# Message passes of a graph kernel in pair order, with part of the rows gathered and part picked by one-hot products

## The diff under test

The message passes go over the 728 tiles in pair order, eight to a group. For each group one product with the identity puts the edges' own terms into a PSUM bank; for the tiles that GpSimd gathers (four and three in turn, 319 of 728 a pass) another adds their rows; for the rest two products a tile pick the rows from the table in SBUF by one-hots of the source within its half block, which DVE (lower half) and ACT (upper half) make. ACT takes the relu out of PSUM, and PE sums each tile as before. The edges' own terms, attributes times both layers' weights, are made once near the start on PE and ACT, stored, and scattered by GpSimd into pair order; the destination records lose their attributes (68 numbers to 4). The pair records hold the source in the place of the type. Left out below are semaphores, small tables of offsets and the prologues.

```diff
@@ -70,10 +70,25 @@
 GPP = TILES // GRP
 assert NGC == 2 * GPP and NGC * GC == TP
 META = 4
-REC = META + F
+REC = META
 NQT = 4
 QCOL = [98, 98, 98, 97]
 assert sum(QCOL) == EC
+
+TG = 8
+NTG = -(-EC // TG)
+TH = 4
+NTH = -(-EC // TH)
+TR = 3
+
+MG = 8
+NMG = TP // MG
+MR = 4
+MQ, MREST = NMG // MR, NMG % MR
+LT = -(-TP // P)
+
+FETCH = [4, 3, 4, 3]
+MPICK = MG - min(FETCH)
 MCH = 8
 MT = TILES // MCH
...
             return nc.dram_tensor(name, shape, dt, kind="Internal").ap()
 
         records_p = dram("records_p", (P * TP, MW))
+        terms = dram("terms", (P * EC, 2 * F))
+        records_a = dram("records_a", (P * TP, 2 * F))
+        low_rows = dram("low_rows", (1, TP * P), BF16)
         records_d = dram("records_d", (P * TILES, REC))
         starts = dram("starts", (1, PAIRS))
@@ -239,7 +258,20 @@
         part = hop
         hT, xyT, yT = at(9600, ROWS), at(12800, ROWS), at(4800, ROWS)[0:F]
         r64 = at(1600, NB * F).rearrange("p (b d) -> p b d", b=NB)
-        t64 = at(3200, NB * F).rearrange("p (b d) -> p b d", b=NB)
+        own_ring = at(23000, TR * TG * F).rearrange("p (s c f) -> p s c f", s=TR, c=TG)
+        ownT = at(24536, 2 * TH * P).rearrange("p (s c) -> p s c", s=2)[0:F]
+        own_out = at(25560, TR * TG * HID).rearrange("p (s c f) -> p s c f", s=TR, c=TG)
+        term_ring = at(24000, TR * TG * HID).rearrange("p (s c f) -> p s c f", s=TR, c=TG)
+        message_table = at(9600, (NB + 1) * F).rearrange("p (b d) -> p b d", b=NB + 1)
+        picks = [at(11264 + h * MR * MPICK * P, MR * MPICK * P).rearrange("p (s c) -> p s c", s=MR) for h in range(2)]
+        places = at(16384, MR * MG * P).rearrange("p (s j c) -> p s j c", s=MR, j=MG)
+        edge_ring = at(20480, MR * MG * HID).rearrange("p (s j f) -> p s j f", s=MR, j=MG)
+        low_ring = at(24576, MR * MG * P // 2, BF16).rearrange("p (s c) -> p s c", s=MR)
+        relu_ring = at(26624, MR * MG * F).rearrange("p (s c) -> p s c", s=MR)
+        away = at(28672, 2 * MPICK * P // 2, BF16).rearrange("p (s c) -> p s c", s=2)
+        row_ring = at(29312, MR * max(FETCH) * F).rearrange("p (s c) -> p s c", s=MR)
+        src_at = at(33200, TP, I32)
+        low_out = at(32768, LT * P // 2, BF16)
         adj_ring = at(17920, NCH * CHB * P).rearrange("p (j c) -> p j c", j=NCH)
         rec_ring = at(21120, 2 * KR * REC).rearrange("p (h c r) -> p h c r", h=2, c=KR)
@@ -504,19 +573,6 @@
             sp.wait_ge(x_zeroed, 1)
             sp.dma_start(x[0:LASTN, FULLB, :], a["x"][FULLB * P:NODES, :]).then_inc(x_in, 16)
 
-            attr = a["edge_attr"][0:COLS * P, :].rearrange("(c p) f -> p c f", p=P)
-
-            def load_attr(k):
-                if k >= 2:
-                    wait_quarter(sp, k - 2)
-                n = min(QCOL[k], COLS - Q0[k])
-                sp.dma_start(rec_ring[:, k % 2, 0:n, META:REC], attr[:, Q0[k]:Q0[k] + n, :]).then_inc(attr_in[k % 2], 16)
-                if n < QCOL[k]:
-                    sp.dma_start(rec_ring[0:TAIL, k % 2, n, META:REC], a["edge_attr"][COLS * P:EDGES, :])\
-                        .then_inc(attr_in[k % 2], 16)
-
-            load_attr(0)
-            load_attr(1)
@@ -540,6 +596,35 @@
             for to_, of in loads:
                 sp.dma_start(to_, of).then_inc(weights_in, 16)
 
+
+            own = a["edge_attr"][0:COLS * P, :].rearrange("(c p) f -> p c f", p=P)
+            own_terms = terms.rearrange("(p c) f -> p c f", p=P)
+
+            def fill_terms(t):
+
+                sp.dma_start(term_table[:, t:t + AFILL, :],
+                             zeros[:, :].bitcast(FP32).unsqueeze(1).to_broadcast([P, AFILL, 2 * HID])).then_inc(filled_a, 16)
+
+            sp.wait_ge(zeros_made, 1)
+            def load_own(g):
+                n = min(TG, COLS - g * TG)
+                if g >= TR:
+                    sp.wait_ge(own_turned, min(2 * (g - TR + 1), NTH))
+                sp.dma_start(own_ring[:, g % TR, 0:n, :], own[:, g * TG:g * TG + n, :]).then_inc(own_in[g % TR], 16)
+                if g == NTG - 1:
+                    sp.dma_start(own_ring[0:TAIL, g % TR, n, :], a["edge_attr"][COLS * P:EDGES, :]).then_inc(own_in[g % TR], 16)
+
+            for g in range(TR):
+                load_own(g)
+            for g in range(NTG):
+                n = min(TG, EC - g * TG)
+                sp.wait_ge(own_copied, min(2 * (g + 1), NTH))
+                sp.dma_start(own_terms[:, g * TG:g * TG + n, :], own_out[:, g % TR, 0:n, :]).then_inc(terms_stored[g % TR], 16)
+                if g + TR < NTG:
+                    load_own(g + TR)
+                if g * AFILL < TP // 2:
+                    fill_terms(g * AFILL)
+
             for par in range(2):
                 sp.wait_ge(scattered_p[par], 16 * rows_of_chunks(EC, par))
             sp.dma_start(meta, pair_table).then_inc(meta_in, 16)
@@ -548,8 +633,6 @@
                 sp.wait_ge(a_copied, last_chunk_of(d))
                 o = d % 2 * NS * SB
                 sp.dma_start(adj[d * P:(d + 1) * P, :], stage_a[:, o:o + ROWS]).then_inc(a_stored[d % 2], 16)
-                if d in (12, 22):
-                    load_attr(2 + (d == 22))
 
...
+                    scattered_terms(sp, NTG - 1)
                     wait_counts(sp)
                     sp.wait_ge(acc_done, natural(GATHERS[1]))
                     for r in range(4 * NB):
@@ -584,15 +668,35 @@
                                      stage_c[:, 1, u % SBUFS, 0:c1 - c0].rearrange("p (k c) -> p k c", c=P))\
                             .then_inc(c_stored[1][u % SBUFS], 16)
                 if PASSES[n].get("attr"):
-                    sp.wait_ge(table_made, g + 1)
-                    sp.dma_start(tables[n].rearrange("(p b) d -> p (b d)", p=P), t64.rearrange("p b d -> p (b d)"))\
-                        .then_inc(table_stored, 16)
-                    with sp.Fori(0, ITERS) as i:
-                        for s in range(RING):
-                            sp.wait_ge(summed, i * RING + (GPP * g + s + 1))
-                            sp.dma_start(attr_ring[:, s, :, :],
-                                         edge_table[:, bass.ds(i * (RING * GRP) + s * GRP, GRP), META:REC])\
-                                .then_inc(att_loaded[s], 16)
+                    l = g - 2
+                    if l == 0:
+
+                        sp.wait_ge(low_copied, 1)
+                        for k in range(LT):
+                            m = min(P, TP - k * P)
+                            sp.dma_start(low_rows.rearrange("o (t e) -> (o t) e", e=P)[k * P:k * P + m, :],
+                                         low_out[0:m, k * P:(k + 1) * P]).then_inc(low_stored, 16)
+                        sp.wait_ge(low_stored, 16 * LT)
+                        sp.wait_ge(acc_done, natural(11))
+
+                    def load_group(i, s):
+                        q, _ = turn_of(l, s)
+                        g0 = i * MR + (NMG * l + s + 1)
+                        t0 = i * (MR * MG) + s * MG
+                        sp.wait_ge(picked_lo, g0)
+                        sp.wait_ge(picked_hi, g0)
+                        k = FETCH[s] * P
+                        sp.dma_start(low_ring[:, q, k:], low_rows[:, t0 * P + k:(t0 + MG) * P].to_broadcast([P, MG * P - k]))\
+                            .then_inc(low_in[q], 16)
+                        sp.wait_ge(msg_made, g0)
+                        sp.dma_start(edge_ring[:, q, :, :], tile_terms[:, t0:t0 + MG, :]).then_inc(edge_in[q], 16)
+
+                    for u in range(NMG):
+                        if u == MR:
+                            sp.wait_ge(table_made, g + 1)
+                            sp.dma_start(tables[n].rearrange("(b p) d -> p b d", p=P), message_table[:, 0:NB, :])\
+                                .then_inc(table_stored, 16)
+                        load_group(u // MR, u % MR)
             sp.wait_ge(table_made, len(GATHERS) + 1)
             sp.dma_start(out[0:FULLB * P, :].rearrange("(b p) f -> p b f", p=P), x[:, 0:FULLB, :]).then_inc(out_stored, 16)
@@ -622,6 +726,31 @@
                     out=records_p, out_offset=bass.IndirectOffsetOnAxis(ap=slot_p[0:n, r:r + 1], axis=0),
                     in_=recs[0:n, r, :], in_offset=None).then_inc(scattered_p[r // SCH % 2], 16)
 
+
+            own_terms = terms.rearrange("(p c) f -> p c f", p=P)
+
+            def load_terms(g):
+                n = min(TG, EC - g * TG)
+                nc.gpsimd.dma_start(term_ring[:, g % TR, 0:n, :], own_terms[:, g * TG:g * TG + n, :]).then_inc(term_in[g % TR], 16)
+
+            for s in range(TR):
+                pool.wait_ge(terms_stored[s], 16 * len(range(s, NTG, TR)))
+            pool.wait_ge(filled_a, 16 * (TP // 2 // AFILL))
+            load_terms(0)
+            load_terms(1)
+            for g in range(NTG):
+                pool.wait_ge(term_in[g % TR], 16 * (g // TR + 1))
+                for c in range(g * TG, min((g + 1) * TG, EC)):
+                    m = P if c < COLS else TAIL
+                    nc.gpsimd.indirect_dma_start(
```

(284 more changed lines are left out.)

77 lines of the change are left out of this document (31 added, 46 removed).

## The computation

```python
def _mpnn_layer(h, efeat, src, dst, W_msg, b_msg, W_app, b_app, residual=True):
    h_src = h[src]
    m = jax.nn.relu(jnp.concatenate([h_src, efeat], axis=-1) @ W_msg + b_msg)
    agg = jax.ops.segment_sum(m, dst, num_segments=h.shape[0])
    h_new = jax.nn.relu(jnp.concatenate([h, agg], axis=-1) @ W_app + b_app)
    if residual:
        h_new = h_new + h
    return h_new
...
x = _layernorm(x + _L0_gnn_ref(x, src, dst, edge_weight, ...))   # three layers of two hops
x = _layernorm(x + _L1_gnn_ref(edge_index, x, edge_type_8, ...)) # two typed layers
x = _layernorm(x + _L2_gnn_ref(x, edge_index, ...))              # two hypergraph layers
x = _layernorm(x + _L3_gnn_ref(x, edge_attr_64, src, dst, ...))  # h1, h2 = two _mpnn_layer calls
```

## The kernel as it stood

| what | before |
|---|---|
| time, median of three | 4863.01 us |
| profiled execution, time / span | 4854.06 / 4852.2 us |
| PE busy | 3712.5 us (77%) |
| GpSimd (POOL) busy | 2438.3 us (50%) |
| DVE / ACT busy | 1438.6 / 1110.2 us |
| mean granted clock of PE | 0.669 |
| chain that ended last | PE 37%, POOL 36%, issue 13% |

### Its profile

One profiled execution on the slowest core, in us unless ns is written; L12 is line 12 of the kernel. 1 busy time (PEld: TensorE's weight loads), 2 busy tenths in 40 slices (PEclk: granted clock), 3 DMA queues, 4 the chain that ended last, 5 costly groups with the idle time before them and its releaser, 6 DMA issues.

```text
span 4852.2 us, 72971 instructions
## 1 busy us (share of the span) xinstructions
PE 3712.5 (77%) x19714; PEld 2940.2 (61%) x19715; DVE 1438.6 (30%) x4770; ACT 1110.2 (23%) x2169; POOL 2438.3 (50%) x2482
## 2 busy tenths in 40 slices
PE   5500088899999899777777557879997999889996
PEld 4500066688496599555554445654556888778885
DVE  8500088740000100444442433431233222122222
ACT  3200036500000000013452663007441111111111
POOL 0777788777000000177771756740004777557774
PEclk8555589999999899655555555558895555555555
DMA  3300025559878888312233332136562222222222
GB/s 139 72 2 2 2 84 196 171 181 295 278 243 266 317 288 284 116 40 61 70 81 84 91 83 61 26 54 224 194 226 44 52 52 52 32 53 52 52 52 30
DMA packets 439576, 570.54 MB, mean 118 GB/s; under 512 B 262443, under 2 KB 286652, under 8 KB 433820
## 3 DMA queue, kind: packets, MB, share of 16 engines
q1 hardware_dynamic: 358588, 472.40, 30.9%
q0 software_dynamic: 79712, 82.19, 9.2%
q10 hardware_dynamic: 1152, 14.48, 0.7%
HBM read 440.99 MB, written 127.84 MB: 117 GB/s over the span
## 4 chain that ended last, share of the span: by engine, by line
PE 37%; POOL 36%; issue 13%; ACT 5%; DMA 4%; DVE 4%; ACTq 1%; POOLq 0%; SPq 0%; DVEq 0%
POOL arena L663 29%; PE ps L797 11%; POOL records_p L621 8%; PE ps L873 6%; PE ps L759 6%; PE ps L821 5%; DMA arena<-adj 2%; PE ps L1013 2%; ACT arena L1187 1%; PE ps L922 1%; ACT ps L1191 1%; PE ps L1067 1%; PE ps L1040 1%; DVE arena L1354 1%; DMA arena<-table,arena 1%
## 5 line engine op out<-in xcount | busy, mean ns | idle before, releaser
L663 POOL DMA_INDIRECT arena<-table,arena x1664 | 1580.2, 950 | 1082.5 <-DMA table<-arena 532.1
L902 PE MATMUL ps<-arena 128*128 128x64 f32 x3328 | 790.2, 426 | 234.3 <-ACT arena L1234 111.5
L902 PEld LDWEIGHTS ps<-arena 128*128 128x128 f32 x3328 | 733.1, 329 | 317.9 <-issue 306.1
L759 PE MATMUL ps<-arena 128*128 128x256 f32 x1456 | 343.4, 393 | 465.7 <-DVE arena L1543 417.8
L759 PEld LDWEIGHTS ps<-arena 128*128 128x128 f32 x1456 | 279.4, 196 | 530.7 <-issue 493.1
L797 PE MATMUL ps<-arena 128*128 x5000 | 573.0, 278 | 22.2 <-DMA arena<-adj 22.1
L797 PEld LDWEIGHTS ps<-arena 128*128 128x128 f32 x5000 | 569.6, 194 | 26.5 <-DMA arena<-adj 16.0
L642 POOL DMA_INDIRECT records_d<-arena,slot_d x391 | 464.3, 1187 | 121.2 <-issue 118.0
L621 POOL DMA_INDIRECT records_p<-arena,slot_p x391 | 379.5, 971 | 233.2 <-issue 123.1
L652 POOL DMA_DIRECT2D table<-arena x10 | 5.5, 551 | 919.6 <-DVE arena L1673 832.7
L922 PE MATMUL ps<-arena 128*128 128x256 bf16 x728 | 285.3, 392 | 182.3 <-ACT ps L1191 106.3
(11 more groups left out here) (273 smaller groups left out, 3703.9 us busy)
## 6 DMA issues: line engine op xcount, KB each, us to landing
arena<-adj SPq DMA_DIRECT2D x750, 320.0 KB, 3.5
adj<-arena SPq DMA_DIRECT2D x25, 1600.0 KB
arena<-cnt_s SPq DMA_DIRECT2D x50, 800.0 KB, 4.4
arena<-cnt_d SPq DMA_DIRECT2D x50, 800.0 KB, 4.4
arena<-table,arena POOLq DMA_INDIRECT x1664
arena<-records_d SPq DMA_DIRECT2D x104, 256.0 KB, 3.1
records_d<-arena SPq DMA_DIRECT2D x16, 884.0 KB, 13.1
arena<-records_d ACTq DMA_DIRECT2D x8, 1768.0 KB, 9.8
```

Source lines behind the costliest of these rows:

```text
L663: nc.gpsimd.indirect_dma_start(out=msg_ring[:, s, j * F:(j + 1) * F], out_offset=None, in_=tables[n], in_offset=bass.IndirectOffsetOnAxis( ...
L759: last = nc.tensor.matmul(ps[:, bass.ds(cols[j], SB)], to_f[s][:, j, :], from_f[s][:, j, :], start=False, stop=False, skip_group_check=True)
L902: last = nc.tensor.matmul(ps[:, bass.ds(c, d)], sel_ring[:, s, j, :], rhs, start=False, stop=False, skip_group_check=True)
```

## Measured

Run time stayed within half a per cent, up by 0.33%.

The kernel went from 4860.66 us (4852.26 to 4864.83) to 4876.44 us (4850.59 to 4907.11), medians of fifteen runs each. The ratio is 1.0033, with a 95% interval of 1.0017 to 1.0048: slower by a third of a per cent. The single times of the changed kernel lie over 56 us, those of the kernel before over 13. The profiled execution took 4864.64 us, 10.6 more than that of before.

What follows compares the result with a forecast made beforehand. The message passes were taken as bound by GpSimd's gathers with PE close behind, and by PE after the change. 4863 - 70 (two passes) + 20 (traffic of the edge terms) = 4813 us, range 4700 to 5080.

Steps and rivals of the forecast that it cites:

- The clock would rise in the message passes: Message passes: a pass slowed to clock 0.50 would be wholly PE-bound, without gaps, so the granted clock rises from 0.50.
- A group of eight costs 5.2 us of PE at full clock, a pass 485 us: Message passes: 17 x 0.229 + 1.35 = 5.2 us a group, about 485 us a pass, 35 us saved in each.
- the price of a gather: Message passes: 945 ns plus about 0.3 us of issue, 1.25 us; 319 gathers a pass take 399 us.
- The preparation costs 20 us: Before the message passes: traffic of 391 further scatters, filling and storing terms compete with matrix loads; 20 us allowed.
- The destination records would come just in time: Preparation: delayed by 391 scatters from near 1210 us to 1750, just ahead of the hop sum ending near 1828.
- The strongest way to the other side: Message passes: clock stays near 0.50, each takes some 950 us, kernel about 5,700 us; chance of slower 0.35.

## Review

### Why the prediction was wrong

The prediction was 4813 us, 50 faster. The kernel came out at 4876, a third of a per cent slower. It had PE's share of the passes and the clock right, and missed what the padding does to the DMA and how much the preparation costs.

**The main cause.** The message passes gave back 40 us where they could have given 135, because the padding of the pair records names source 0. The last 202 of the 728 tiles are padding alone, and each gather of one reads the same 256 bytes 128 times. There a packet of GpSimd's queue, which carries the gathers, took 666 ns, against 86 to 103 ns earlier in the pass and 74 ns when padding named different rows. The 16 engines were 0.9 busy, a 512 KB load of edge terms took 29 us, PE had gaps of 5.0 and 2.6 us and its clock fell to 0.61 to 0.88 in the windows that followed. The lower clock cost more than the gaps: 34 of the 48 us in the first pass. With only the rows named by padding altered the kernel took 4754 us, 2.2% under the kernel before, and each pass 465 us instead of 513. The second cause is the preparation: with the padding as it was, but without reload and scatter of the edge terms, the kernel took 4794 us, and with both altered 4705 us.

The Trainium skill says, in "DMA: Bandwidth & Descriptors", section "Queues, rings and completion order", that each DMA engine takes turns between the queues, a packet at a time. The trace fits this but doesn't show the order of the packets: in the slow stretch 2528 packets of the gathers took 61.9% of the engines' time and 7141 of the other queue, which brings the edge terms, 29.8%.

**The clock would rise in the message passes.** Right. The reasoning was that a pass at 0.50 would be bound by PE alone, hence without gaps, and that a PE without gaps was granted 0.98 in the hops. The windows show PE 120.00 of 120 us busy at 1.00, and 0.92 over the pass, against 0.50 before. The Trainium skill, "TensorE: Matmul & The Clock Gate", section "What's actually happening", has the gate follow how busy PE has been; the trace agrees, also on the way down: behind PE's gaps of 5.0 and 2.6 us the picks took 4.16 us instead of 2.18.

**A group of eight costs 5.2 us of PE at full clock, a pass 485 us.** The mechanism was right and the size nearly so. Undisturbed, a group took 5.03 us and a pass with spread padding 465 us, 20 under the forecast. The products of PE for all 728 tiles were in the sum; what was not is that the tail isn't like the rest. The step that failed is the price of a gather: it was taken from its issue on GpSimd, 1.25 us, and the DMA behind it was put at nothing. What the runs show in its place are 48 us a pass, 513 against 465, for 202 tiles of gathers that read one row. The price stood in the trace of before. Its message passes end with 13 tiles of padding, and there the queue had:

```profile
q0 software_dynamic: 544, 0.56, 57.8%
```

for 4190 to 4222 us, 0.578 x 32 x 16 / 544 = 544 ns a packet, against this from 3860 to 3980 us, 0.146 x 120 x 16 / 3068 = 91 ns:

```profile
q0 software_dynamic: 3068, 3.15, 14.6%
```

Both are of the kernel before. With 13 tiles it cost some 8 us at the end of a pass, where the chain of waits shows a gather of 8.48 us; with 202 it reached over the last third of the pass.

**The preparation costs 20 us.** This term was too small: it cost 48 up to the first gather of the messages. Four parts are seen. In the first hop pass, where the engines were full already at 305 GB/s, GpSimd's queue carried 18.8 MB, nearly all of it edge terms, instead of 4.1, and the pass took 43 us more; with the scatters left out it took 144 us, less than before the change. The second hop with its layer took 10 us more, since the scatters ran on until 1303 us, 66 us into it. The scatter of pair records ended 11.5 us later, beside the filling and storing of the terms. A last 12 us came between the hops and the first gather, and their cause is open. Against that stand 29 us saved in the last two hop passes. There the destination records, narrower now, are loaded on a third queue, 0.85 MB instead of 14.48, and PE's waits for the matrix fell from 20.3 to 0.7 us; the saving stayed, at 30 us, when the scatters of edge terms were left out. I had read the DMA share of 0.77 of the whole stretch from 970 to 1500 us as room; the first hop pass alone stood at 0.94.

**The destination records would come just in time.** Their last scatter started at 1807.3 us, later than the 1750 forecast. A scatter of terms had held GpSimd for 48.8 us; in the run with spread padding, where none did, the last one started at 1743.3 us. The late destination records did no harm that is seen: the last two hop passes took less than before.

**The strongest way to the other side** was a clock that stays at 0.50, with 5,700 us. It did not come about. The kernel came out slower by a way that was not named.

**Where the rest of the gain went.** With message passes over the 66 groups that hold edges the kernel took 4513 us, in one run. Pair order bounds the tiles by 728 for any input, where destination order needs 416, and each group of eight costs 5.02 us of PE whether or not it holds an edge: 25 empty groups make 125 us a pass. That was in the sum, and it is a large part of why the forecast gain was small.

### What to carry to other kernels

Padding entries of an index list are real traffic, and their value matters: let them name different rows, or leave the tiles that hold nothing else out of the pass. Where a tile's padding can fill a whole transfer, price the transfer from the end of a pass in the trace (the queue's share of time over its packets), not from the middle and not from the issuing engine. Before adding traffic beside a stage, take the DMA share of that stage alone: an average of 0.77 over 530 us hid 0.94 over the 148 that mattered, and there more bytes meant more time, 1.33 times the bytes and 1.29 times the time.

### What the runs showed that I had not expected

- Reading one row of 256 bytes over and over cost 666 ns a packet on the gathers' queue, nine times the 74 ns of the same gathers over different rows. Before the tail, where tiles are padded in part, the same is seen in small: 103 and 86 ns in the changed kernel, against 0.094 x 204 x 16 / 4547 = 67 ns from 3860 to 4064 us with spread rows. Whether the memory's row, its channel or the engines' side is what repeats badly is open.
- The kernel's time scatters more where padding names one row: 4851 to 4907 us in fifteen runs and 4757 to 4813 in four without the scatters, against 4746 to 4758 and 4696 to 4716 in four each with spread padding. Why is not shown.
- One scatter of the edge terms held GpSimd for 48.8 us in the changed kernel, and one for 40.8 us in the run over 66 groups, while the longest took 2.1 us in the run with spread padding. It lies beside the building of the weighted matrix, where others took 3.4 us each. DVE was busy 50.00 of 50 us beside it, but in the run with spread padding it was just as busy at that time and no scatter took long, so the cause is open. It matters: with it the scatters reach into the second hop.
